# A four-layer graph network: fewer shared-expert blocks in the routing, and another order of work in the attention layers

**Profiler page.** How to read it: one execution, slowest core, us unless ns; L and a number is a source line. 1 busy time by engine, 2 the same in 40 slices (tenths; PEclk the granted TensorE clock), 3 DMA queues, 4 the chain that set the end, 5 groups by cost and what they waited for, 6 DMA issues and landing times.

```text
span 2541.3 us, 33373 instructions
## 1 busy us (share of the span) xinstructions
PE 2013.3 (79%) x14566; PEld 1084.6 (43%) x14568; DVE 536.8 (21%) x905; ACT 521.9 (21%) x978; POOL 261.1 (10%) x373
## 2 busy tenths in 40 slices
PE   9999999999778665666777766566667799999777
PEld 5753377335565222222333422222236555554343
DVE  6037700674354000000000000000015300101111
ACT  0159810894240000000000000000004111111100
POOL 1227700573000000000000000000000000000000
PEclk9999999999759877788889877878866899999979
DMA  5530023000502999999999999999950499899932
GB/s 193 137 112 1 1 103 114 8 1 1 223 1 102 428 430 429 430 429 429 427 428 428 428 428 428 425 429 421 429 232 1 200 384 412 333 404 391 385 136 88
DMA packets 80344, 686.67 MB, mean 270 GB/s; under 512 B 42953, under 2 KB 42953, under 8 KB 43346
## 3 DMA queue, kind: packets, MB, share of 16 engines
q1 hardware_dynamic: 80210, 684.67, 65.1%
HBM read 683.86 MB, written 0.79 MB: 269 GB/s over the span
## 4 chain that ended last, share of the span: by engine, by line
PE 52%; DMA 31%; ACT 10%; DVE 4%; issue 2%; SPq 1%; POOL 0%; DVEq 0%; ACTq 0%; POOLq 0%
DMA ring<-in_weights 29%; PE ps L647 8%; ACT ps L1542 5%; PE ps L1237 4%; PE ps L1021 4%; PE ps L1255 3%; PE ps L1220 3%; PE ps L1032 3%; PE ps L1209 3%; DMA late<-in_weights 3%; PE ps L960 3%; PE ps L786 3%; ACT late L1517 2%; PE ps L800 1%; PE ps L915 1%
## 5 line engine op out<-in xcount | busy, mean ns | idle before, releaser
L1021 PE MATMUL ps<-ring,scratch 128*32 128x256 f32 x3120 | 244.3, 461 | 157.7 <-DMA ring<-in_weights 157.7
L1880 DVE TENSOR_TENSOR scratch<-ps,qTs 128x1024 f32<-128x1024 f32 x192 | 231.2, 1222 | 202.6 <-ACT ps L1542 200.6
L1021 PEld LDWEIGHTS ps<-ring,scratch 128*32 128x32 f32 x3120 | 107.8, 129 | 291.2 <-DMA ring<-in_weights 200.0
L2011 DVE TENSOR_TENSOR scratch<-scratch,ps 128x128 f32<-128x128 f32 x96 | 27.6, 288 | 922.4 <-ACT scratch L1638 922.4
L1542 ACT ACTIVATE ps<-ps,bgr 128x1024 f32<-128x1024 f32 x192 | 204.8, 1084 | 30.4 <-PE ps L786 28.8
L786 PE MATMUL ps<-late 64*128 64x512 f32 x768 | 199.4, 624 | 10.9 <-DVE scratch L1880 9.7
L1021 PE MATMUL ps<-late,scratch 128*32 128x256 f32 x1488 | 123.5, 482 | 77.2 <-DMA late<-in_weights 69.8
L1638 ACT ACTIVATE scratch<-ps 128x128 f32<-128x128 f32 x96 | 26.6, 277 | 761.0 <-PE ps L1021 761.0
L1032 PE MATMUL ps<-ring,scratch 128*32 128x384 f32 x1040 | 135.4, 626 | 23.9 <-ACT scratch L1640 23.9
L562 POOL TENSOR_TENSOR scratch<-scratch 128x512 f32<-128x512 f32 x96 | 121.7, 1268 | 301.3 <-DVE scratch L1880 295.0
L542 POOL TENSOR_TENSOR late<-late,mask 32x256 f32<-32x256 f32 x192 | 113.4, 606 | 61.6 <-ACT late L1489 53.5
(11 more groups left out here) (337 smaller groups left out, 2514.3 us busy)
## 6 DMA issues: line engine op xcount, KB each, us to landing
ring<-in_weights SPq DMA_DIRECT2D x197, 2304.0 KB, 21.0
late<-in_weights SPq DMA_DIRECT2D x91, 2304.0 KB, 21.3
qTs<-in_qT SPq DMA_DIRECT2D x32, 96.0 KB, 3.0
x<-in_x SPq DMA_DIRECT2D x1, 768.0 KB, 4.7
out<-x SPq DMA_DIRECT2D x1, 768.0 KB, 3.6
sm<-in_small SPq DMA_DIRECT2D x1, 347.0 KB, 5.2
bgr<-in_small SPq DMA_DIRECT2D x16, 0.8 KB
scratch<-in_edges SPq DMA_DIRECT2D x1, 51.0 KB, 2.0
```

What stands on the lines that cost most here:

```text
L1021: last = mm(ps[32 * j:32 * j + 32, 0, 0:2 * P], xe[par][:, 3 * part + kk, :], unit(u)[:, b:b + 2 * P], start=part == 0 and kk == 0, stop=p ...
L1880: tt(prod(c)[:, bs, :, :], ps[:, b:b + 2, :].rearrange("p a (i n) -> p a i n", n=NB), q_re[:, c % 4, c // 4, :].rearrange("p (b i) -> p b ...
```

**Old kernel.**

- median of 3 runs: 2528.87 us (2528.44 to 2539.56)
- profiled execution: 2542.9 us, span 2541.3 us
- TensorE busy: 2013.3 us (79%)
- VectorE, ScalarE busy: 536.8 us, 521.9 us (21% each)
- chain that ended last: PE 52%, DMA 31%, ACT 10%, DVE 4%
- DMA ring<-in_weights in that chain: 29%
- read from HBM: 683.86 MB

**Task.**

```python
# graph layer of blocks 2 and 3: 12 heads of 64
ft = einsum('nhd,ed->nhe', hh, W_fc)
e = leaky_relu(a1[src] + a2[dst], 0.2)     # a1, a2: products of ft with attn_l, attn_r
ee = exp(e - segment_max(e, dst)[dst])
alpha = ee / segment_sum(ee, dst)[dst]
out = relu(einsum('nhd,ed->nhe', hh, W_res) + segment_sum(alpha * ft[src], dst))

# feed-forward of block 2
scores = sigmoid(x @ gate_weight.T)                 # 256 x 16
topk_score, topk_ids = top_k(scores.T, 32)          # each expert takes 32 nodes
xg = x[topk_ids]
out = (silu(xg @ Wg.T) * (xg @ Wu.T)) @ Wd.T        # 16 experts, 3072 wide
y = scatter_add(out * topk_score)
shared = silu(x @ Ws_g.T) * (x @ Ws_u.T) @ Ws_d.T   # 1536 wide: twelve column blocks of 128
return y + shared
```

**Patch.** Two of the twelve column blocks (one unit) are computed in the routing instead of four. The other ten go into five experts, 6 to 10, instead of four; the code of expert 11 is written out beside them without shared work. The number of slots stays six. In the routing a group of six shared matmuls follows score rows 3, 5, 7 and 9, and a down product rows 11 and 13. In the attention layers ScalarE takes the first exponentials before it copies the residual product, each head's exponentials are signalled by themselves, the table for Exp is loaded ahead of the first scores, the last three heads' rows are asked for earlier, and VectorE's copies move behind part of the next heads' work.

```diff
@@ -48,10 +48,10 @@
 E3, FT3 = 8, 3
 CAP3 = P // 2
 SH_FT = 12
-SH_EARLY = 4
+SH_EARLY = 2
 SH_UNITS = (SH_FT - SH_EARLY) // 2
 MIX = E1 // 2 - 2
-MIXED = range(MIX, MIX + SH_UNITS)
+MIXED = range(MIX, MIX + SH_UNITS + SH_UNITS % 2)
 UB = 36
 UW = UB * P
 RING = 4
@@ -91,7 +91,7 @@
-SPARE = SH_EARLY // 2
+SPARE = 2
 WIDE = RING + SPARE
@@ -896,9 +896,9 @@
                 natural(1, "res")
                 rows(2)
                 pe.wait_ge(sem("a2_ready"), n + 1)
-                pe.wait_ge(sem("res_ready"), n + 1)
                 def turn(h):
+                    pe.wait_ge(sem("att_exp"), n * HEADS + h + 1)
                     if h >= 2:
                         pe.wait_ge(*copied(n, h - 2))
                     for sh in range(NH):
@@ -917,16 +917,16 @@
                     last.then_inc(sem("head_done"), 1)
                 for gi in range(HEADS // HG):
-                    G = n * (HEADS // HG) + gi
-                    if gi == 1:
-                        rows(3)
-                    pe.wait_ge(sem("att_exp"), G + 1)
                     h = gi * HG
                     turn(h)
                     for q in range(HG):
                         if q + 1 < HG:
                             turn(h + q + 1)
+                        if h + q == 0:
+                            pe.wait_ge(sem("res_ready"), n + 1)
                         collect(h + q)
+                        if h + q == 0:
+                            rows(3)
             gat(0, 2)
@@ -974,15 +974,14 @@
                     used(shared_unit(f), last)
-            for f in range(SH_EARLY):
-                for q in range(4):
-                    score_row(4 * f + q)
-                    if q < 2:
-                        sh_gu(f, q)
-                    elif f:
-                        sh_down(f - 1, q - 2)
+            for e in range(E1):
+                score_row(e)
+                if e in (3, 5, 7, 9):
+                    sh_gu((e - 3) // 4, (e - 3) // 2 % 2)
+                elif e in (11, 13):
+                    sh_down(0, (e - 11) // 2)
             for h in range(NH):
-                sh_down(SH_EARLY - 1, h)
+                sh_down(1, h)
             pe.wait_ge(sem("onehots_ready"), 1)
             p1 = view(qflat, 0, NH, E1 * SLOTS)
             for k in range(KD):
@@ -997,7 +996,7 @@
             BODY = 4 * GROUPS
-            assert BODY % WIDE == 0 and 2 * GROUPS % WIDE == 0 and MIX % 2 == 0 and SH_UNITS % 2 == 0
+            assert BODY % WIDE == 0 and 2 * GROUPS % WIDE == 0 and MIX % 2 == 0 and len(MIXED) % 2 == 0
@@ -1044,7 +1043,7 @@
                     last.then_inc(sem("pwe_turn"), 1)
                     for gi in range(GROUPS):
                         group(par, gi)
-                        if mixed and gi == 0:
+                        if mixed and gi == 0 and e < MIX + SH_UNITS:
                             pe.wait_ge(sem("pwe_ready"), e + 1)
                             f = SH_EARLY + 2 * (e - MIX)
                             for q in range(2):
@@ -1064,9 +1063,9 @@
             with pe.Fori(0, MIX // 2) as i:
                 experts1(i, 0)
-            for i in range(MIX // 2, (MIX + SH_UNITS) // 2):
+            for i in range(MIX // 2, MIXED.stop // 2):
                 experts1(i, 0, True)
-            with pe.Fori((MIX + SH_UNITS) // 2, E1 // 2) as i:
+            with pe.Fori(MIXED.stop // 2, E1 // 2) as i:
                 experts1(i, SH_UNITS)
             gat(1, 4)
@@ -1589,7 +1588,7 @@
                         for dh in range(NH):
                             last = A(att(gi)[:, q, dh, :], att(gi)[:, q, dh, :], ACT.Exp,
                                      bias=hm[:, gi % 2, 1, q, dh:dh + 1])
-                    last.then_inc(sem("att_exp"), 1)
+                        last.then_inc(sem("att_exp"), 1)
                 def copy_turned(gi):
                     for h in range(gi * HG, gi * HG + 2):
@@ -1599,6 +1598,7 @@
                         A(att_T(h).rearrange("p a b -> p (a b)"), ps[:, 2 + h % 2, :], ACT.Copy
                           ).then_inc(sem("wT_a"), 1)
+                A(hm[:, 1, 2, 0, 0:1], epst[:, 0:1], ACT.Exp)
                 act.wait_ge(sem("a2_ready"), n + 1)
                 destinations(0)
                 act.wait_ge(sem("ft_done"), n + 1)
@@ -1607,13 +1607,16 @@
                              nat(h).rearrange("p a (b e) -> p a b e", e=HE), ACT.Copy)
                 last.then_inc(sem("ft_ready"), 1)
                 destinations(1)
+                exponential(0)
+                destinations(2)
                 act.wait_ge(sem("res_done"), n + 1)
                 A(view(qflat, 0, 2 * NH, HD), ps[:, 4:8, 0:HD], ACT.Copy).then_inc(sem("res_ready"), 1)
-                A(hm[:, 1, 2, 0, 0:1], epst[:, 0:1], ACT.Exp)
-                for gi in range(NG):
+                copy_turned(0)
+                exponential(1)
+                destinations(3)
+                copy_turned(1)
+                for gi in (2, 3):
                     exponential(gi)
-                    if gi + 2 < NG:
-                        destinations(gi + 2)
                     copy_turned(gi)
             gat(0, 2)
@@ -1651,7 +1654,7 @@
                 expert1(i)
             for e in MIXED:
                 expert1(e, True)
-            with act.Fori(MIX + SH_UNITS, E1) as i:
+            with act.Fori(MIXED.stop, E1) as i:
                 expert1(i)
             gat(1, 4)
@@ -1929,11 +1932,11 @@
                     link(stt(sf, sf, 0.2, sf, ALU.mult, ALU.max))
                     link(tt(s, s, far[:, :, :].unsqueeze(1).to_broadcast([P, HG, NH, N]), ALU.add))
                     if gi >= 2:
-                        v.wait_ge(sem("att_exp"), n * NG + gi - 1)
+                        copy_turned(gi - 2)
+                        v.wait_ge(sem("att_exp"), n * HEADS + (gi - 1) * HG)
                     link(red(m[:, 0, :, :], s, AX.X, ALU.max))
                     ts(m[:, 1, :, :], m[:, 0, :, :], -1.0, None, ALU.mult).then_inc(sem("hmax_ready"), 1)
-                    if gi:
-                        copy_turned(gi - 1)
+                copy_turned(NG - 2)
                 copy_turned(NG - 1)
                 v.wait_ge(sem("res_ready"), n + 1)
                 t = view(scratch, 0, NH, 2, HD)
@@ -1985,9 +1988,8 @@
                     last = stt(jk[:, e % 2, h, 1, 0:w], row[:, 0:w], sc1[:, h, e:e + 1], lt[:, h, 0:w], ALU.is_equal, ALU.mult,
                                accum_out=cnt[:, 1, h, e:e + 1])
                 last.then_inc(sem("rank_taken"), 1)
-                if e >= 4 and e % 4 == 1:
+                if e in (7, 11):
                     sh_act(e // 4 - 1)
-            sh_act(SH_EARLY - 1)
             v.wait_ge(sem("rank_taken"), E1)
             link(tt(cnt[:, 2, :, :], cnt[:, 0, :, :], cnt[:, 1, :, :], ALU.add))
             p1 = view(qflat, 0, NH, E1, SLOTS)
@@ -2021,7 +2023,7 @@
                 expert1(i, pair_unit(0, GROUPS - 1) + 1)
             for e in MIXED:
                 expert1(e, pair_unit(e, GROUPS - 1) + 1 - e * 2 * GROUPS, True)
-            with v.Fori(MIX + SH_UNITS, E1) as i:
+            with v.Fori(MIXED.stop, E1) as i:
                 expert1(i, pair_unit(E1 - 1, GROUPS - 1) + 1 - (E1 - 1) * 2 * GROUPS)
             gat_weights(1)
             v.wait_ge(sem("combined"), E1)
```

**Effect.** Change in run time: -0.88%.

| | before | after |
|---|---|---|
| median of the runs of this comparison | 2536.82 us (2528.44 to 2547.91) | 2516.66 us (2511.24 to 2521.91) |
| ratio, 95% interval | | 0.9912 (0.9895 to 0.9929) |
| profiled execution, span | 2541.3 us | 2516.9 us |
| mean granted clock | 0.873 | 0.886 |

The kernel became faster by 0.9%; 0.0088 x 2536.82 us is 22.3 us (18 to 27 us by the interval). So the time fell into the range, while the gain was more than twice the one that was forecast. (The two medians are 20.2 us apart; the gain by the ratio is used from here on.)

What follows compares the result with a forecast made beforehand. Routing and the two attention layers bound the time around the change, the weight stream at some 429 GB/s from the first expert on. Routing -9, stream +5.5, attention -6 give -9.5 us, about 2519 us, range 2508 to 2529.

Steps and rivals of the forecast that it cites:

- the attention layers' order: Both attention layers: table load off the chain and a copy wait gone, about 3 us a layer, 6 in all.
- the table load that leaves the chain: Attention layers: the exp table's load no longer sits in the chain of waits, 1.28 us a layer.
- TensorE's wait for one copy in the middle: Attention layers: the wait for the copy at 721.34 goes with the last rows asked for earlier, about 1.4 us.
- the rest is TensorE work at a low clock, which the order doesn't shorten: Attention layers: beyond the 3 us a layer, the remaining time is low-clock TensorE work that reordering leaves unchanged.
- The routing: First shared group to token selection: with half the shared groups VectorE's ranks set the pace, 39.3 to about 29.5 us; counted 9.
- The rival: Routing: less dense TensorE stays at the lower clock, selection some 20 us, groups before it double, no routing gain; about 2532 us.
- The stream's price: Weight stream: one unit fewer refetched before the experts, 191 instead of 190 remain; 2.36 MB at 429 GB/s, plus 5.5 us.
- the shared work in a fifth expert is hidden: Experts: the fifth mixed expert's matmuls hide under the weight stream.
- the prediction's two terms: Routing and stream: 9 us gained in the routing, 5.5 us paid for the extra unit fetched after it.

**Why the prediction was right in direction and half the size.**

**The main cause of the gain is the attention layers' order, and it was sized at half.** The prediction counted 3 us a layer, 6 us in all. With the new order alone, and the routing as before, the kernel was 12.7 us faster (0.995, interval 0.9929 to 0.9971), more than half of the 22.3 us. Of that order the statement that counts is the earlier request for the last three heads' scores: with only these rows put back to their old place, the changed kernel took 2533.34 us, ratio 0.9977, and kept a quarter of the gain, 5.8 us, which is what the routing gives by itself (6.1 us). With only these rows moved in the old kernel it was 3.6 us faster, an interval that reaches zero, so it takes the rest of the new order for the full effect.

What it changed in the layer is not what the prediction counted. Up to the first product with the features a layer gained 1.8 to 1.9 us (24.5 or 24.6 to 22.7 us). The prediction had 1.28 us for this, the table load that leaves the chain, so this term was right in kind. The other 1.4 us were to come from TensorE's wait for one copy in the middle, which was to go. It didn't: TensorE waited 1.43 us for ScalarE's copy before and 1.41 us for copies now, most of it for VectorE's. ScalarE's own idle time shrank from 6.02 to 1.93 us, and TensorE's did not. All that the rest of the layer gained is TensorE's busy time over the same instructions at another clock. The stretch from the first product to the first division, in both layers of each kernel (idle is the length less TensorE's busy time):

| kernel | length | TensorE idle | granted clock |
|---|---|---|---|
| before | 29.1, 29.2 | 1.4, 1.5 | 0.56, 0.56 |
| old order, new routing | 26.3, 29.4 | 2.6, 1.6 | 0.70, 0.56 |
| changed, last heads' rows put back | 30.1, 29.0 | 2.1, 2.0 | 0.56, 0.58 |
| old kernel, these rows early | 27.1, 27.2 | 1.7, 2.0 | 0.63, 0.63 |
| new order, old routing | 26.2, 21.1 | 1.4, 2.2 | 0.63, 0.88 |
| changed | 25.3, 21.5 | 1.4, 1.9 | 0.67, 0.84 |
| changed, two blocks left out | 21.2, 27.0 | 2.2, 1.7 | 0.88, 0.63 |

**The step that failed outright: "the rest is TensorE work at a low clock, which the order doesn't shorten".** That it is TensorE work was right, 27.6 of 29.1 us. The clock was not fixed. With the rows early, all eight layers of the table have a clock of 0.63 or more; with the rows late, five of six have 0.58 or less, and one has 0.70. The clocks of whole executions point the same way: on average 0.887 over nine executions of the new order alone against 0.879 over 26 of the kernel before, and 0.882 over twelve with the rows put back against 0.890 over seven of the changed kernel. These averages cover the experts too, and don't say where the clock rose. In both pairs of kernels that differ by this one statement the layers with the earlier rows had the higher clock, but not in the same measure each time: in the changed kernel's second layer the last heads ran at 0.90 instead of 0.50 and took 8.4 instead of 12.6 us, in its first at 0.58. Why the clock follows the order is not shown. With matmuls added in TensorE's gap ahead of the first product the clock was 0.92 and 1.00 in the first half of the stretch, and it fell to 0.50 in the second half nevertheless.

**That the time fell into the range is in part luck.** The sum started from a median of three runs, 2528.87 us; over seven runs the kernel before stands at 2536.82 us, 8 us higher. From there the same sum gives 2527.3 us, 10.7 us above the measured 2516.66 us. The outcome, faster by 0.9%, had been given 0.36, less than the 0.57 for a change within 0.5%.

**The routing was right.** The prediction said that with half the shared groups the ranks on VectorE set the pace, at 1.49 us an expert, and counted 9 us. From the first score row to the selection it is 30.08 us instead of 40.01 us, 9.9 us less, with VectorE busy for 26.30 of 30.10 us. The rival, a low clock in the selection that would take 20 us, didn't come: the selection took 10.58 us, against 10.31 us, at a granted clock of 1.00 in both.

**The stream's price was right.** One unit fewer is used, and so fetched again, before the experts; 5.5 us were counted for it from 2.36 MB at 429 GB/s. In the pair of traces the stretch is 5.2 us longer, and 4.2 us between the averages of four traces with the extra unit and three without. In those three, all with the old routing, the stream moves 425, 423 and 425 GB/s for 180 us late in the experts, where the four have 428 GB/s. By an estimate from these rates that is 1.3 us, which brings the unit back to about 5.5 us. Not foreseen was that the new routing also ends this dip, and why it does is open. Outside it the rate in the page of the kernel after stays at 428 to 430 GB/s through the experts, so the shared work in a fifth expert is hidden, as was said.
```profile
GB/s 195 138 113 1 1 95 111 21 1 1 225 1 121 429 429 429 429 429 430 428 428 428 428 428 428 428 428 428 430 268 1 224 381 410 331 405 390 394 135 89
```
The Trainium skill, "DMA: Bandwidth & Descriptors", section "Bandwidth", gives 425 GB/s for a 16 MB transfer and 435 GB/s as the ceiling of the ports into SBUF; this trace, with 430 GB/s at the most, agrees.

**What the routing change is worth in all.** Between selection and restart of the stream the changed kernel took 1.7 us longer than the kernel before, as the first expert's first matmuls took 5.32 us instead of 3.87 us. That is no cost of the change: this stretch takes 20.9, 22.3 and 21.0 us in three traces with the old routing and 22.6, 21.3, 22.6 and 21.2 us in four with the new one. From the first score row to the last combination the four with the new routing are 5.0 us shorter than the three with the old, on average. The routing change alone measured 6.1 us (interval 2.8 to 9.4 us), and the prediction's two terms make 3.5 us.

**What to carry to other kernels.**

An engine's idle time that an edit removes is no gain by itself. Here the edit cut ScalarE's idle time from 6 to 2 us while the busiest engine's waits kept their size; only the busy and idle time of TensorE over the whole stretch, with the clock beside it, showed what had shortened. Before a stage that a full-rate stream limits, count two things, the time until it restarts and the units already fetched by then; moving work out of the earlier stage gives the first and pays with the second (9.9 us against some 5 us). A stretch that ran at the lower clock in one trace is not bound to do so: take both levels into the range, and look at several traces before a difference between two of them is called a cost or a gain of the change.

**What the runs showed of the hardware that was not expected.**

TensorE's granted clock over the same instructions differs from layer to layer within one execution. With the new order alone the last heads ran at 0.50 in the first layer (1.2 GHz) and at 1.00 in the second (2.4 GHz), 26.2 against 21.1 us from first collect to first division. In the first of these TensorE was busy for all of the last 12.70 us and the clock stayed at 0.50, so a TensorE that the profile shows as busy without a break can be at the lower level throughout. The Trainium skill, "TensorE: Matmul & The Clock Gate", Part 1, says that the moment of the transition varies from run to run for the same kernel. The runs here agree: over seven executions of the changed kernel the mean granted clock lay between 0.886 and 0.895. The layers took 54.5 to 60.4 us for one order of work.

The load of the exponential's table took 1.28 us in the trace before, and the instruction behind it began at once, at 704.92 us. The Trainium skill, "ScalarE: Activation LUTs", section "What ACT_TABLE_LOAD costs", has 1283 ns for the load, which agrees, and about 1380 ns more for a drain; in this trace the copy ahead of the load ended at 703.61 us and the load began at 703.63 us, so no such time shows, and the measurement decides.
